# Split products of a two-layer ViT tower: the weights' parts in three tiles instead of four, the activations' in plain high and low

**Trace summary.** The page is one execution under the profiler, slowest core; times in us unless marked ns, Lnnn a source line. Parts: engine busy times, 40 slices in busy tenths (PEclk is TensorE's granted clock), DMA queues, the critical chain, the costliest instruction groups (busy, mean ns, idle before and its releaser), DMA issues.

```text
span 3298.2 us, 64129 instructions
## 1 busy us (share of the span) xinstructions
PE 2845.3 (86%) x23190; PEld 2629.0 (80%) x23190; DVE 2034.9 (62%) x5286; ACT 1346.3 (41%) x2840; POOL 360.5 (11%) x746
## 2 busy tenths in 40 slices
PE   6688888988888898888889888988898888889868
PEld 5578888888888888888888887888888788878756
DVE  4466566656656665666676666656665665666534
ACT  2244444444444344444434444444444444444421
POOL 0111111101111110110111101111110111110000
PEclk9699999999999999999999999999999999999878
DMA  4342434344334434443433344343434434442331
GB/s 123 115 101 66 97 86 93 71 100 100 71 92 93 95 68 95 100 77 85 102 85 73 89 102 91 72 100 86 82 80 102 100 68 94 88 98 54 83 68 42
DMA packets 127222, 287.54 MB, mean 87 GB/s; under 512 B 28790, under 2 KB 95367, under 8 KB 116172
## 3 DMA queue, kind: packets, MB, share of 16 engines
q1 hardware_dynamic: 127180, 286.97, 39.0%
HBM read 192.23 MB, written 15.00 MB: 63 GB/s over the span
## 4 chain that ended last, share of the span: by engine, by line
PE 58%; DVE 20%; DMA 8%; SPq 6%; issue 5%; ACT 3%; DVEq 0%; POOL 0%; ACTq 0%
PE banks L649 29%; PE banks L697 15%; DMA shared<-low 7%; PE banks L804 6%; DVE inv L1075 4%; DVE hx L970 3%; PE banks L822 3%; DVE stats L956 2%; PE banks L673 1%; SPq L499 1%; SPq L500 1%; SPq L504 1%; DVE sums L1073 1%; PE banks L835 1%; DVE xnT L996 1%
## 5 line engine op out<-in xcount | busy, mean ns | idle before, releaser
L1064 DVE TENSOR_REDUCE nmax<-banks 99x4 f32<-99x788 f32 x384 | 363.8, 976 | 166.6 <-PE banks L804 163.6
L804 PE MATMUL banks<-shared,q_stack 128*99 128x198 f32 x1536 | 233.7, 295 | 142.3 <-DMA shared<-low 104.4
L1245 ACT ACTIVATE probs_rest<-banks 99x396 f32<-99x396 f32 x512 | 243.3, 502 | 268.8 <-PE banks L822 264.1
L593 POOL TENSOR_TENSOR var_eps<-moments,eps 99x2 f32<-99x2 f32 x256 | 50.3, 196 | 2761.4 <-DVE moments L961 2761.4
L804 PEld LDWEIGHTS banks<-shared,q_stack 128*99 128x99 f32 x1536 | 193.9, 195 | 163.3 <-issue 117.3
L822 PE MATMUL banks<-q_stack,shared 128*99 128x198 f32 x1536 | 294.0, 288 | 21.6 <-ACT probs_rest L1245 13.1
L649 PE MATMUL banks<-tok_wT,xT 128*99 128x192 f32 x1536 | 273.5, 329 | 0.9 <-ACT xT L1201 0.9
L649 PE MATMUL banks<-tokT,fc_wT 128*128 128x198 f32 x1920 | 272.7, 297 | 1.3 <-DVE tokT L996 1.3
L1075 DVE RECIPROCAL inv<-sums 128x198 f32<-128x198 f32 x192 | 267.2, 1392 | 6.6
L822 PEld LDWEIGHTS banks<-q_stack,shared 128*99 128x99 f32 x1536 | 197.1, 166 | 86.7 <-ACT probs_rest L1245 63.4
L697 PE MATMUL banks<-w_sb,hidT 128*99 128x192 f32 x1536 | 265.8, 326 | 0.0
(11 more groups left out here) (190 smaller groups left out, 5498.0 us busy)
## 6 DMA issues: line engine op xcount, KB each, us to landing
shared<-w_split SPq DMA_DIRECT2D x64, 1188.0 KB
xin<-in_x_dram SPq DMA_DIRECT2D x32, 1176.0 KB
w_sb<-in_L_ffn_W_dram SPq DMA_DIRECT2D x64, 576.0 KB, 7.9
w_last<-w_split SPq DMA_DIRECT2D x64, 384.0 KB
q_stack<-hi SPq DMA_DIRECT2D x128, 148.5 KB
q_stack<-low SPq DMA_DIRECT2D x128, 148.5 KB
shared<-hi SPq DMA_DIRECT2D x128, 148.5 KB
shared<-low SPq DMA_DIRECT2D x128, 148.5 KB
```

Source lines behind the costliest of these rows:

```text
L593: g.tensor_tensor(var_eps[p][:], moments[p][:, :, 1], eps[0:R, 0:T], ALU.add).then_inc(eps_added[p], 1)
L804: last = t_.matmul(b[n % 4][0:R, t * SP_:(t + 1) * SP_], q_stack[p][:, n, t * R:(t + 1) * R], k_stack[p][:, n, :], start=True, stop=True)
L1064: v.tensor_reduce(nmax1[p][:, :, 2 * j:2 * j + 2].rearrange("p t h -> p h t"), src, AX, ALU.max, negate=True).then_inc(nmax1_ready[p], 1)
L1245: s_.activation(ring(p, s).rearrange("p k s -> p (k s)"), b[s % 2][0:R, 0:T * SP_], ACT.Exp).then_inc(p1_ready[p], 1)
```

**Old kernel.**

- median of 3 runs: 3307.47 us (3301.5 to 3311.77)
- span of the profiled execution: 3298.2 us
- PE busy: 2845.3 us (86%), 23190 matmuls
- PEld busy: 2629.0 us (80%), 23190 weight loads
- DVE busy: 2034.9 us (62%), 5286 instructions
- ACT busy: 1346.3 us (41%)
- POOL busy: 360.5 us (11%)
- DMA: 287.54 MB, mean 87 GB/s
- chain that ended last, by engine: PE 58%, DVE 20%, DMA 8%, SPq 6%, issue 5%, ACT 3%

**Reference program.**

```python
# h: (64, 197, 192); every product below contracts over the 192 features
h = tokens(x)                                            # patches @ W + b, class token, pos_embed
n = layernorm(h)                                         # layer 0, attention: one head, 192 wide
h = h + softmax(n @ Wq @ (n @ Wk).T / sqrt(192)) @ (n @ Wv)
n = layernorm(h)                                         # layer 0, feed-forward: 1 of 3 experts per image
h = h + score * (gelu(n @ W1[e] + b1[e]) @ W2[e] + b2[e])    # W1[e]: (192, 768)
n = layernorm(h)                                         # layer 1, attention: 12 heads, 16 wide
h = h + attention12(n @ w_qkv.T) @ w_proj.T + b_proj
n = layernorm(h)                                         # layer 1, feed-forward (patch tokens)
h = h + gelu(n @ fc1.T + fc1_b) @ fc2.T + fc2_b          # fc1: (768, 192)
```

**Modification.** Weights: three tiles instead of four. Tile 0 is the high part of the first 128 rows, tile 1 their low part, and tile 2 has the high part of the last 64 rows above their low part. Activations: part 0 is high in both blocks, part 1 is low in both (the second block has its 64 rows twice, as before). The last two of the five matmuls take activation high and activation low against weight tile 2. VectorE writes the low part of a turned tile in one instruction over both blocks where it took two, one of them with a scalar read from a tile; in `q0`, where the result takes the role of the weight, it takes two where it took one, the second over 64 partitions. The expert's W1 is 3 x 768 values per partition and comes in one transfer instead of two (3072 values); `headT` no longer lies at the same address as `w1_last`, which is gone. The last 72 columns of `shared`, which no weight load writes any more, are cleared once.

```diff
-        qk_fold = sb("qk_fold", [128, 2, 2, DD], F32R)
-        attn_wv = sb("attn_wv", [128, 2, 2, D], F32R)
-        qk_wT = sb("qk_wT", [128, 2, 2, 4 * KC], F32R)
-        v_wT = sb("v_wT", [128, 2, 2, D], F32R)
-        fc1_wT = sb("fc1_wT", [128, 2, 2, HC * 128], F32R)
+        qk_fold = sb("qk_fold", [128, 3, DD], F32R)
+        attn_wv = sb("attn_wv", [128, 3, D], F32R)
+        qk_wT = sb("qk_wT", [128, 3, 4 * KC], F32R)
+        v_wT = sb("v_wT", [128, 3, D], F32R)
+        fc1_wT = sb("fc1_wT", [128, 3, HC * 128], F32R)
...
-                    parts = w1_split[bass.ds(e, 1)].rearrange("o p a k f -> (o p) (a k f)")
-                    sp.dma_start(shared[p][:].bitcast(F32), parts[:, 0:HEADS * SP_]).then_inc(w1_loaded[p], 16)
-                    sp.dma_start(w1_last[p][:].bitcast(F32), parts[:, 3 * F:]).then_inc(w1_loaded[p], 16)
+                    sp.dma_start(w1_sb[p].bitcast(F32), w1_split[bass.ds(e, 1)].rearrange("o p a f -> (o p) a f")
+                                 ).then_inc(w1_loaded[p], 16)
...
             def products(x, w):
-                return [(x(0, 0), w(0, 0)), (x(0, 0), w(1, 0)), (x(1, 0), w(0, 0)), (x(1, 1), w(0, 1)),
-                        (x(1, 1), w(1, 1))]
-
+                return [(x(0, 0), w(0)), (x(0, 0), w(1)), (x(1, 0), w(0)), (x(0, 1), w(2)), (x(1, 1), w(2))]
+
+            def weighted(dst, w, x):
+                return accumulate(dst, [(b, a) for a, b in products(lambda part, k: x[:, part, k, :], w)])
...
             def columns(w, cols=slice(None)):
-                return lambda part, k: w[:, part, k, cols]
-
-            def swapped(pairs):
-                return [(b, a) for a, b in pairs]
+                return lambda a: w[:, a, cols]
+
+            def queries(p, t):
+                return lambda a: xnT[p][:, a % 2, a // 2, t * R:(t + 1) * R]
...
+            for p in range(2):
+                v.memset(shared[p][:, 3 * F:].bitcast(F32), 0.0)
...
                     dve.wait_ge(xn_high[p], norm_count(n, it))
-                    for k, f in enumerate((-1.0, upper_factor[:, 0:1])):
-                        last = v.scalar_tensor_tensor(
-                            out=dst[:, 1, k, :], in0=dst[:, 0, k, :].bitcast(F32), scalar=f,
-                            in1=b[TURN_BANK[n]][:, k * SP_:(k + 1) * SP_], op0=ALU.mult, op1=ALU.add)
-                    last.then_inc(xnT_ready[p], 1)
+                    v.scalar_tensor_tensor(out=dst[:, 1, :, :].rearrange("p k s -> p (k s)"),
+                                           in0=dst[:, 0, :, :].bitcast(F32).rearrange("p k s -> p (k s)"), scalar=-1.0,
+                                           in1=b[TURN_BANK[n]][:, 0:2 * SP_], op0=ALU.mult, op1=ALU.add
+                                           ).then_inc(xnT_ready[p], 1)
...
                 elif name == "q0":
                     dve.wait_ge(g_high[p], it + 1)
-                    v.scalar_tensor_tensor(
-                        out=xnT[p][:, 1, :, :].rearrange("p k s -> p (k s)"),
-                        in0=xnT[p][:, 0, :, :].bitcast(F32).rearrange("p k s -> p (k s)"), scalar=-1.0,
-                        in1=b[3][:, 0:2 * SP_], op0=ALU.mult, op1=ALU.add).then_inc(g_ready[p], 1)
+                    v.scalar_tensor_tensor(out=xnT[p][:, 1, 0, :], in0=xnT[p][:, 0, 0, :].bitcast(F32), scalar=-1.0,
+                                           in1=b[3][:, 0:SP_], op0=ALU.mult, op1=ALU.add)
+                    v.scalar_tensor_tensor(out=xnT[p][64:, 0, 1, :], in0=xnT[p][64:, 0, 1, :].bitcast(F32), scalar=-1.0,
+                                           in1=b[3][64:, SP_:2 * SP_], op0=ALU.mult, op1=ALU.add).then_inc(g_ready[p], 1)
```

More of the change, by code:

```diff
@@ L115, in vit_kernel @@
         not_cls = sb("not_cls", [R, 1])
-        upper_factor = sb("upper_factor", [128, 1])
         minus_half = sb("minus_half", [128, T])
@@ L155, in two @@
                 return [sb(f"{name}{p}", shape, dt, stack) for p in range(2)]
-            w1_sb, w1_last, k_stack, headT = [], [], [], []
             shared = two("shared", [128, HEADS * SP_], F32R)
[L159 to L164, removed]
+            headT = two("headT", [128, GROUPS, SP_])
+            w1_sb = [shared[p][:, 0:3 * F].rearrange("p (a f) -> p a f", a=3) for p in range(2)]
+            k_stack = [shared[p][:].rearrange("p (h s) -> p h s", h=HEADS) for p in range(2)]
             k_slots, q_slots = [[s[p][:].bitcast(F32).rearrange("k (h e) s -> k h (e s)", e=2) for p in range(2)]
@@ L291, in vit_kernel @@
         cls_out_stored, cls_ready, combined = sem("cls_out_stored"), sem("cls_ready"), sem("combined")
-        w1_split = nc.dram_tensor("w1_split", (EXPERTS, 128, 2, 2, F), F32, kind="Internal").ap()
+        w1_split = nc.dram_tensor("w1_split", (EXPERTS, 128, 3, F), F32, kind="Internal").ap()
         b2_parts = nc.dram_tensor("b2_parts", (2, EXPERTS, D), F32, kind="Internal").ap()
@@ L324, in vit_kernel @@
             for k, ins in enumerate(feature_blocks([qkv_n[:, e, :]])):
-                dst = [qk_wT[:, part, k, e * KC:(e + 1) * KC].rearrange("p (d h) -> p h d", h=HALF) for part in range(2)]
-                turns.append((ins, dst[0], HD ** -0.5 if e < 2 else 1.0, dst[1]))
+                dst = [qk_wT[:, a, e * KC:(e + 1) * KC].rearrange("p (d h) -> p h d", h=HALF) for a in range(3)]
+                turns.append((ins, dst[2 * k], HD ** -0.5 if e < 2 else 1.0, dst[1 + k]))
         for k, ins in enumerate(feature_blocks([qkv_n[:, e, :] for e in (4, 5)])):
-            turns.append((ins, v_wT[:, 0, k, :], 1.0, v_wT[:, 1, k, :]))
+            turns.append((ins, v_wT[:, 2 * k, :], 1.0, v_wT[:, 1 + k, :]))
         for g in range(GROUPS):
@@ L333, in vit_kernel @@
             for k, ins in enumerate(feature_blocks([fc1_n[:, c + j, :] for j in range(3)])):
-                dst = [fc1_wT[:, part, k, c * 128:(c + 3) * 128] for part in range(2)]
-                turns.append((ins, dst[0], 1.0, dst[1]))
+                dst = [fc1_wT[:, a, c * 128:(c + 3) * 128] for a in range(3)]
+                turns.append((ins, dst[2 * k], 1.0, dst[1 + k]))
         for c, ins in zip(range(0, HC, 2), folded(fc2_n, HC)):
@@ L530, in store_w1 @@
                     sp.wait_ge(w1_low, u + 1)
-                    sp.dma_start(w1_split[u // 2, :, :, u % 2, :], w1_stage[u % STAGED][:].bitcast(F32)
+                    e, k = divmod(u, 2)
+                    sp.dma_start(w1_split[e, :, 2 * k:2 + k, :], w1_stage[u % STAGED][:, 0:2 - k, :].bitcast(F32)
                                  ).then_inc(w1_stored[u % STAGED], 16)
@@ L680, in values @@
                 last.then_inc(v_done[p], 1)
-            def w1_row(p, a):
-                return w1_last[p] if a == 3 else w1_sb[p][:, a, :]
             def hidden(p, n, j, chunk):
-                rows = tokens(p, None, (xnT, tokT)[n])
                 for c in (2 * j, 2 * j + 1):
-                    last = accumulate(bank[p][HIDDEN_BANK[n][j]][:, (c % 2) * SP_:(c % 2 + 1) * SP_],
-                                      swapped(products(rows, chunk(c))))
+                    last = weighted(bank[p][HIDDEN_BANK[n][j]][:, (c % 2) * SP_:(c % 2 + 1) * SP_], chunk(c),
+                                    (xnT, tokT)[n][p])
                 last.then_inc(hid_done[p], 1)
@@ L732, in stages @@
                     for m in range(2):
-                        last = accumulate(b[3][:, m * SP_:(m + 1) * SP_], swapped(products(
-                            tokens(p, None, tokT), columns(qk_fold, slice(m * 128, (m + 1) * 128)))))
+                        last = weighted(b[3][:, m * SP_:(m + 1) * SP_], columns(qk_fold, slice(m * 128, (m + 1) * 128)),
+                                        tokT[p])
                     last.then_inc(g_done[p], 1)
@@ L743, in stages @@
                     for t in range(T):
-                        last = accumulate(b[3][0:R, t * SP_:(t + 1) * SP_], swapped(products(
-                            tokens(p, None, tokT), columns(xnT[p], slice(t * R, (t + 1) * R)))))
+                        last = weighted(b[3][0:R, t * SP_:(t + 1) * SP_], queries(p, t), tokT[p])
                     last.then_inc(s0_done[p], 1)
@@ L769, in stages @@
                     if name == "hid0_0":
-                        pe.wait_ge(w1_loaded[p], 64 * it + 64)
-                    hidden(p, 0, int(name[5]), lambda c: lambda part, k: w1_row(p, 2 * part + k)[:, c * 128:(c + 1) * 128])
+                        pe.wait_ge(w1_loaded[p], 48 * it + 48)
+                    hidden(p, 0, int(name[5]), lambda c: columns(w1_sb[p], slice(c * 128, (c + 1) * 128)))
                 elif name[:4] == "out0":
@@ L783, in stages @@
                     for e in (2 * j, 2 * j + 1):
-                        last = accumulate(b[1 + j][0:KC, (e % 2) * SP_:(e % 2 + 1) * SP_], swapped(products(
-                            tokens(p), columns(qk_wT, slice(e * KC, (e + 1) * KC)))))
+                        last = weighted(b[1 + j][0:KC, (e % 2) * SP_:(e % 2 + 1) * SP_],
```

(27 more changed lines are left out.)

**Forecast.** TensorE, busy 86% of the span, was taken to bound the kernel. Terms of 13 - 4 + 8 = 17 us off gave 3290 us, between 3270 and 3305, with 0.66 for faster by over 0.3%.

**Outcome.** Change in run time: +0.37%.

The changed kernel took 3320.07 us (median of 5 runs, 3317.07 to 3322.27) against 3307.47 us before (median of the 5 runs beside it, 3301.5 to 3311.77): a ratio of 1.0037 with a 95% interval of 1.0024 to 1.005. It is slower, by 12.6 us. The profiled execution was 20 us longer than the one of before, whose span of 3298.2 us lies some 7 us further under its kernel's median than the one of the changed kernel does.

A forecast was written before the change was run, and what follows sets the result against it.

The forecast's parts named there:

- TensorE's work stays: On TensorE: the five matmuls of a product, their shapes and weight loads stay, so its work does not change.
- the durations: On VectorE: merged instruction 567 ns for 352 and 414, 51 us saved over 256 turns; q0 two of about 352 ns.
- The wait for the first attention's turned tile: TensorE waits for this tile 64 times out of 64; at 0.20 us each, 13 us gained.
- The other turns: VectorE time saved before reductions, norms and reciprocals on the chain: about a fifth of 38 us, 8 us gained.
- q0's split: q0's tile ends a wait of TensorE 28 times; at 0.14 us each, 4 us lost.
- the rival forecast: VectorE's saving all slack, q0's split delays both images (9 us), more TensorE idling: about 3318 us; slower by over 0.3%: 0.05.
- The W1 load: Load loses a quarter of 1572 KB and one issue; TensorE waits for it once, at the start: priced at nothing.

**Why the prediction was wrong: the waits shrank nearly as summed up, TensorE's clock did not stay.**

The main cause: with VectorE's merged instructions TensorE idles less, but it spends more of its time at half clock. In the profiled executions its idle time fell by 14.6 us (452.9 to 438.3), while its unchanged 23190 matmuls were busy for 34.7 us more (2845.3 to 2880.0) at a mean granted clock of 0.922 in place of 0.940. The sum is the 20.1 us between the two spans. The medians differ by 12.6 us (3307.47 to 3320.07).

**"TensorE's work stays."** This is the step that failed. The instructions stayed, their time did not. The prediction summed waits and durations and had no term for the clock, although the kernel before already spent 8.6 us of an iteration of 95.7 us, on average, at half clock (1.2 GHz). After the change it was 12.1 us. At the same clock an iteration was 0.3 us shorter than before, but 11 of 29 took over 96.5 us, against 1 of 29 before. In one of those, twenty matmuls took 4.47 us at half clock, which an iteration earlier took 2.40 us at full clock, behind pauses of nearly the same length. The Trainium skill, in "TensorE: Matmul & The Clock Gate", section "HAM oscillation — how this bites in real kernels", says that waits of TensorE inside a loop can throttle it again each time round. By that rule the time of a loop with pauses isn't its sum of instructions and waits, and this trace agrees: half clock sets in after a pause in every iteration. The waits of the page's example are for DMA and last about 3 to 5 us. Here shorter ones did it too: half clock set in within 1.5 us of the end of pauses of 1.92 and 1.56 us.

**That the clock is the reason, and not a longer path,** rests on two runs. The merged turns alone in the kernel before (the products of the last 64 features then have wrong operands, of the same sizes) take work from VectorE and add none. They gave 3320.22 us (ratio 1.0038, interval 1.0019 to 1.0057) at a clock of 0.924: the whole slowdown, with TensorE's idle time down from 452.9 to 439.5 us in the profiled execution. The changed kernel with one useless copy of 181 ns per image on VectorE, which lengthened TensorE's pauses ahead of the turned tiles by 0.1 us, back to nearly what they had been, took 3303.05 us (0.9973, interval 0.9954 to 0.9993), at a clock of 0.930 and with 2 long iterations. Of the 17.7 us by which its span is shorter than the changed kernel's, 15.6 are busy time of the same matmuls. Nor are the matmuls slower for another reason: in iterations at a clock of 0.95 TensorE is busy 84.8 to 85.1 us before and after the change. And the kernel before, unedited, took 3298.2 to 3301.97 us in executions at a clock of 0.942 and 3333.26 to 3336.87 us in those at 0.929 and 0.930.

**VectorE: the durations were right, what they save was not.** One instruction over 396 columns was forecast at 567 ns and took 558; the two of q0 were forecast at 352 ns each and took 362 and 364. But the 352 and 414 ns of before were added up as if one followed the other, and they overlap: the second starts 0.24 us after the first. VectorE's timeline of before, then of after:

```profile
1002.10 0.33 DVE L996 SCALAR_TENSOR_TENSOR tokT<-tokT,banks 128x198 fp32r<-128x198 f32 x1
1002.34 0.42 DVE L996 SCALAR_TENSOR_TENSOR tokT<-tokT,upper_factor,banks 128x198 fp32r<-128x198 f32 x1
```

```profile
1003.17 0.54 DVE L993 SCALAR_TENSOR_TENSOR tokT<-tokT,banks 128x396 fp32r<-128x396 f32 x1
```

The pair took 0.66 us from start to end and the merged instruction 0.54, so a turn saves 0.12 us and not 0.20. Over the 256 turns the time in which VectorE is busy with them fell from 174.7 to 143.0 us, 32 us where 51 were forecast. For q0's tile it rose from 36.3 to 46.4 us, 10 us where 9 were forecast.

**What of it lies on the path: 17 us were summed up, and TensorE's idle time fell by 14.6, by other terms.** The wait for the first attention's turned tile was to fall by 13 us and fell by 8.0 (2.04 to 1.92 and 1.31 to 1.19 us each), the 0.12 us of a turn. The other turns were to bring 8 us; TensorE's waits for the second attention's heads (`headT`) fell from 34.6 to 27.4 us and for the normed tokens (`hx`) from 31.4 to 26.3, 12 us together. Against that stands a wait that was not in the sum, for the second attention's head stacks: it rose from 104.4 to 119.9 us (34 to 39 times), and to 126.5 us with the merged turns alone. In the short iterations it was 3.2 us before and 3.4 after, and it appeared for the other image, with up to 1.4 us, in the long ones. By the period of an iteration the gain is smaller than by the idle time: the sum had 0.53 us an iteration, and at equal clock the iterations show 0.3 us in a stretch of five (95.4 against 95.7 us, and again 95.1 against 95.4 us with TensorE's pauses filled) and 0.25 us over all 29. That is about 8 to 10 us in 32 iterations, an estimate from those periods. It was hardly ever seen whole: about half of the iterations of before had less half clock than any after the change.

**q0's split** was priced at 4 us of loss, and in the rival forecast at 9 us with more idling, 3318 us in all. That number is near the measured one by luck, and its reason is wrong: TensorE idled less. Its waits for q0's tile fell from 22.8 to 19.0 us. With the merged turns alone they were 10.1 us, so the split does cost some 9 us of that wait, but 6.6 of them come off the wait for the head stacks. In time nothing shows: the merged turns alone gave 1.0038, the whole change 1.0037. The kernel before with q0's instruction cut in two, a milder split whose halves overlap, gave 1.0002 (0.9976 to 1.0029).

**The W1 load: right.** It was priced at nothing. Alone in the kernel before it gave 0.9989 (0.9969 to 1.0009), with the wait for the head stacks at 105.9 us.

What stays open: why a pause of the same length is followed by a shorter stretch at half clock in one iteration and a longer one in another. The runs show that a shift of 0.1 us in the loop decides how often it happens, not the rule by which. Nor does the mean clock alone give the time of another kernel: the changed one with the useless copy took 3303.05 us at 0.930, where the kernel before took over 3333 us at that clock. Filling the pauses with matmuls left 2.9 us of half clock an iteration in the kernel before and 6.5 in the changed one, and the filled changed kernel was still the slower one (3299.32 against 3286.11 us). So the change was never timed free of half clock; that it would be faster then rests on single iterations at equal clock.

**What to carry to other kernels.**

Where a kernel with pauses in its loop shows a mean granted clock below 1, as this one did (0.940), a sum of instruction and wait times leaves a term out: count the time at half clock per iteration, and give the forecast a range that lets it move by as much as the change saves. Here the time at half clock moved by 3.5 us an iteration for a change that saved about 0.3. Compare iterations of equal clock to see what a change is worth, and compare medians to see what it costs. Before adding up the durations of neighbouring instructions of one engine, look at their starts: two of 352 and 414 ns took 0.66 us here. A saving on an engine that TensorE waits for is worth taking only together with what it does to TensorE's pauses; here matmuls whose results nobody reads, put into the pauses of the kernel before, were worth 20 us (3286.11 against 3306.49 us on the same chip), more than the change was forecast to bring.

**What the runs showed of the hardware that was not expected.**

- Half clock followed pauses well under the longest ones of the loop (3.4 us). In the changed kernel a pause of 1.56 us in the wait for the patch copies was followed by half clock in the long iteration, and by none 97 us earlier. TensorE's row and the windows behind it for both (us, busy times, then the granted clock):

```profile
1080.29 1.23 PE L706 MATMUL banks<-ident,xg 84*128 84x84 f32 x14 [1.56 <-DVE xT L978]
...
1080.00:1082.00 2.00, 1.71 (x22) 1.60 (x26) 1.56 (x3) 1.09 (x2) 0.85 (x2) 1.00 0.00 0
1082.00:1084.00 2.00, 1.92 (x26) 1.33 (x19) 1.97 (x8) 1.86 (x5) 0.27 (x1) 1.00 0.00 0
```

```profile
1177.40 1.23 PE L706 MATMUL banks<-ident,xg 84*128 84x84 f32 x14 [1.56 <-DVE xT L978]
...
1177.00:1179.00 2.00, 1.60 (x18) 1.61 (x18) 1.55 (x3) 0.99 (x2) 0.85 (x2) 0.89 0.00 0
1179.00:1181.00 2.00, 2.00 (x20) 0.94 (x20) 1.32 (x7) 1.25 (x3) 0.37 (x1) 0.50 0.00 0
```

- Adding 0.1 us to the changed kernel's pauses ahead of two stages made it 17 us faster, and adding 42 matmuls to each iteration of the kernel before made it 20 us faster.
- With 55 float32 matmuls of 128 x 56 per iteration in the pauses, TensorE was busy 91% of the span of the kernel before, and its mean granted clock was 0.941 all the same. With 42 float32r matmuls of 128 x 192 it was busy 90%, and the clock was 0.967; in the changed kernel the same 42 gave 91% and 0.950. The runs don't say why.
